# Two layers of a graph network on one core: scatter-adds over three copies of the sums instead of four

## The chip, the cores and the metric

One core of a Trainium2 chip runs the kernel. The metric is device time in microseconds (us). The kernel before took 5875.28 us, the median of three runs (5871.48 to 5880.36).

## What is computed

The graph has 6250 nodes with 160 features each and 200000 edges, sorted by their destination. Both layers have the same form:

```python
h = relu(layernorm(x))                  # per node
s, v = maps of h                        # 64 scalars, 32 vectors of 3 per node
w = relu(edge_attr_64 @ W_fc1) @ W_fc2  # 224 weights per edge (silu in layer 1)
msg = products of w, s[node], v[node] and the edge's unit vector   # 480 per edge
agg = segment_sum(msg, other_node, num_segments=N)
x = x + gate(agg @ W_out + skip(h))
```

Layer 0 reads the node rows at `dst` and sums into the rows at `src`, which are in random order; layer 1 reads at `src` and sums at `dst`, which is sorted. All is float32.

## The kernel before

The program has six parts, one after the other, each in a block of its own that all engines enter and leave together: a setup, node stage 0, the edge stage of layer 0, node stage 1, the edge stage of layer 1, node stage 2.

**Node stages** (`node_phase`, L478) walk the nodes in 10 steps of 640. SyncE (SP) loads a step's rows two steps ahead (L523). In stages 1 and 2 VectorE (DVE) first adds up the copies of the sums (`summed`, L586): with four copies one add of 1920 elements per lane (L593) that folds copies 2 and 3 onto 0 and 1, and one of 960 (L599) that folds 1 onto 0. Then come the gate, the new x, layer norm, two transposes and the maps on TensorE (PE), and ScalarE (ACT) copies them out. Stage 0 and 1 store the layer's table of rows and put the skip term into copy 0 of that layer's sums. In stage 0 GpSimd (POOL) also fills copies 1 to 3 of layer 0's sums with zeros, six transfers of 812.5 KB per copy (L565 to L571). Stage 2 reads two copies where the keys are sorted, as they are here (`choose`, L509).

**The edge stage of layer 0** (`edge_phase`, L783) works through 200 groups of 8 tiles of 125 edges. Each group goes through the engines as a pipeline. The node rows needed are picked on PE from a small window of the table (`x_window`). DVE forms the messages (`half_products`, L1542: ten operations per half group), PE turns and maps them, DVE adds the vector part (`finish`, L1571: L1576 and L1579), PE sums edges of one tile that have the same key (`sum_pair`), ACT writes 8 output tiles of 125 x 192 (`sums_out`, L1420) and DVE the row number of each (`slots`, L1591, and `same_keys`, L1581). POOL then sends each tile with an indirect DMA that adds its rows onto those in HBM (`scatter`, L1077; the DMA itself is L1093). The output tiles have two buffers of 8: ACT overwrites a pair of tiles two groups later, once their scatters have landed (L1422, L1424).

**The order of the scatters** is by four copies of the sums. Two transfers that add onto the same rows must not overlap. Scatter j of a group goes to copy j % 4, and POOL waits, before it issues a scatter, for the landing of the fourth scatter before it (L1085 to L1091), which went to the same copy. So at most four are under way. POOL's sequencer passes this wait with the semaphore instruction at L1092, and the trace shows when. POOL has nothing else to do in this stage.

**SP's loads** in the same stage come in one bunch per group: the window (L975), the keys of the group broadcast over the lanes (500 KB, L954), the edge features (250 KB, L936), the rows' numbers (two of 125 KB, L963), and small ones.

**The edge stage of layer 1** takes the branch for sorted keys (`windows`), which has no scatters: SP stores one window per group into copy 1.

```python
                    if j >= ACCS:
                        pool.wait_ge(added[b][j - ACCS], (i + 1) * 16)
                    elif b:
                        pool.wait_ge(added[0][j + G - ACCS], (i + 1) * 16)
                    else:
                        if due(i):
                            pool.wait_ge(added[1][j + G - ACCS], i * 16)
                    pool.sem_inc(passed, 1)
```

Of the kernel before, what the change touches and what calls it, by code (L numbers as in the profile page):

```python
# [31 lines left out]
ALU = mybir.AluOpType  # L32
# [20 lines left out]
X_ROUNDS = ((4, 5), (6, 7), (0, 1), (2, 3))  # L53
NEAR = 64
QUARTER = 32
ACCS = 4
ACC_ROWS = NODES + 2 * P
LANES = 128
WINDOW = 128
# [30 lines left out]
def loop(engine, first, end, body, peel=1):  # L90

    for i in range(first, first + peel):
        body(i)
    with engine.Fori(first + peel, end) as i:
        body(i)


def exists(i):
# [8 lines left out]
def allocate(nc, ctx):  # L107
# [3 lines left out]
    def sb(name, shape, dt=FP32):  # L111
# [35 lines left out]
    k.rhat = nc.dram_tensor("rhat", [P, GROUPS * G * 3], FP32).ap()  # L147
    k.acc = [[nc.dram_tensor(f"acc{l}_{n}", [ACC_ROWS, OUT], FP32).ap() for n in range(ACCS)]
             for l in (0, 1)]
# [36 lines left out]

ZEROINGS = (ACCS - 1) * ZERO_PARTS + 1

# [289 lines left out]
def node_phase(nc, k, phase, x_in, x_out):  # L478
# [7 lines left out]
    with ctx:  # L486
# [22 lines left out]
        def choose(engine, program):  # L509

            if phase < 2:
                program(ACCS if combine else 0)
                return
# [59 lines left out]
        @block.vector  # L573
        def _(dve):
            tt = nc.vector.tensor_tensor

            def program(copies):
                done = 0

                def step(ins):  # L580
                    nonlocal done
                    done += 1
                    ins.then_inc(s.dve_step.semaphore, 1)
                    s.dve_step.reached(dve, done)

                def summed(n):  # L586

                    b, p = n % LOADS, lanes_of(n)
                    A, pre = acc[b][0:p, :, :, :], acc[b][0:p, 0, :, :]
                    s.loaded[b].reached(dve, 16 * (1 + copies) * (n // LOADS + 1))  # L590
                    if copies == 4:
                        both = A[:, 0:2, :, :].rearrange("p a t c -> p (a t c)")
                        step(tt(both, both, A[:, 2:4, :, :].rearrange("p a t c -> p (a t c)"), ALU.add))  # L593
                    if phase == 2:
                        step(tt(pre, pre, A[:, 1, :, :], ALU.add))  # L595
                        tt(pre, pre, bc(k.attr_c[0:p, n * NB:(n + 1) * NB], 2, OUT),  # L596
                           ALU.mult).then_inc(s.summed.semaphore, 1)
                    else:
                        tt(pre, pre, A[:, 1, :, :], ALU.add).then_inc(s.summed.semaphore, 1)  # L599

                def gated(n):

                    b, g, p = n % LOADS, gate[n % 2], lanes_of(n)
                    pre = acc[b][0:p, 0, :, :]
                    s.summed.reached(dve, n + 1)
                    s.gated.reached(dve, n + 1)
                    if n:
                        s.x1_ready.reached(dve, n)
                    tt(y[0:p, :, 0:S_CH], pre[:, :, 0:S_CH], g[0:p, :, 0:S_CH], ALU.mult)  # L609
                    step(tt(y[0:p, :, S_CH:CH].rearrange("p t (c m) -> p t c m", c=3),  # L610
                            pre[:, :, 96:OUT].rearrange("p t (c m) -> p t c m", c=3),
                            bc(g[0:p, :, S_CH:96], 2, 3), ALU.mult))
                    if n > 1:
                        s.x1_stored[n % 2].reached(dve, 16 * (n // 2))
                    tt(x1[n % 2][0:p, :, :], x[b][0:p, :, :], y[0:p, :, :], ALU.add).then_inc(s.x1_ready.semaphore, 1)  # L615

                def centred(n):

                    b, p = n % 2, lanes_of(n)
                    of = src[b if combine else n % LOADS][0:p, :, :]  # L620
                    if combine:
                        s.x1_ready.reached(dve, n + 1)
                    else:
                        s.loaded[n % LOADS].reached(dve, 16 * (n // LOADS + 1))
                    step(nc.vector.tensor_reduce(sum_x[0:p, :], of, AX.X, ALU.add))
                    step(nc.vector.tensor_scalar(mean[0:p, :], sum_x[0:p, :], 1.0 / CH, None, ALU.mult))
                    tt(cent[b][0:p, :, :], of, bc(mean[0:p, :], 2, CH), ALU.subtract).then_inc(s.centred.semaphore, 1)

                def spread(n):

                    b, p = n % 2, lanes_of(n)
                    s.squared.reached(dve, n + 1)
                    step(nc.vector.tensor_reduce(sum_sq[0:p, :], square[b][0:p, :, :], AX.X, ALU.add))
                    nc.vector.tensor_scalar(var[b][0:p, :], sum_sq[0:p, :], 1.0 / CH, 1e-5, ALU.mult,
                                            ALU.add).then_inc(s.var_ready.semaphore, 1)

                def normed(n):

                    b, p = n % 2, lanes_of(n)
                    s.std_ready.reached(dve, n + 1)  # L640
                    step(nc.vector.reciprocal(rstd[0:p, :], std[b][0:p, :]))
                    s.centred.reached(dve, n + 1)
                    if n > 1:
                        s.transposed.reached(dve, n - 1)
                    by = bc(rstd[0:p, :], 2, 128)
                    nc.vector.scalar_tensor_tensor(h_a[b][0:p, :, :], cent[b][0:p, :, 0:128], 0.0, by, ALU.max, ALU.mult)
                    nc.vector.scalar_tensor_tensor(
                        h_b[b][0:p, :].rearrange("p (t c) -> p t c", c=V_CH), cent[b][0:p, :, 128:CH], 0.0,
                        bc(rstd[0:p, :], 2, V_CH), ALU.max, ALU.mult).then_inc(s.normed.semaphore, 1)

                if combine:
                    summed(0)
                for n in range(STEP_COUNT + 1):
                    if combine and n + 1 < STEP_COUNT:
                        summed(n + 1)
                    if n < STEP_COUNT:
                        if combine:
                            gated(n)
                        if project:
                            centred(n)  # L660
                    if project and n:
                        normed(n - 1)
                    if project and n < STEP_COUNT:
                        spread(n)
                return done

            choose(dve, program)
# [97 lines left out]
    n = STEP_COUNT  # L765
# [17 lines left out]
def edge_phase(nc, k, layer, ef, idx, idx_rows, keycol, keys, vec, e0=None):  # L783
# [12 lines left out]
    with ctx:  # L796
# [89 lines left out]
        LAST = GROUPS // 2 - 1  # L886
# [38 lines left out]
        def _(sp):  # L925
            def program(x_window):
# [51 lines left out]
                def both(i, last=False):  # L978

                    part = i - 2 if layer == 0 and isinstance(i, int) else None  # L980
                    for b in (0, 1):
                        if part in range(ZERO_PARTS):
                            for copy in ((1,), () if x_window else (2, 3))[b]:
                                zero_part(sp, k, 1, copy, part)
                        if not (last and b):
                            load_early(*((i + 1, 0) if b else (i, 1)))
                        load_vectors(i, b)
                        if x_window and not last:
                            load_rows(i + 1, b)
                            load_window(i + 1, b)  # L990
                        if exists(before(i, b)[0]):
                            load_keys(i, b)
# [71 lines left out]
        def _(pool):  # L1064
            def program(x_window):
# [8 lines left out]
                        pool.wait_ge(messages[b], i * 2)  # L1074
                    pool.sem_inc(passed, 1)

                def scatter(i, b, j):  # L1077
                    if isinstance(i, int) and i + b + j == 0:
                        if layer == 0:
                            pool.wait_ge(k.zeroed[0], 16 * ZEROINGS)  # L1080
# [8 lines left out]
                    else:  # L1089
                        if due(i):  # L1090
                            pool.wait_ge(added[1][j + G - ACCS], i * 16)  # L1091
                    pool.sem_inc(passed, 1)  # L1092
                    pool.indirect_dma_start(k.acc[layer][j % ACCS],  # L1093
                                            bass.IndirectOffsetOnAxis(ap=slot[b][:, j:j + 1], axis=0),
                                            outs[b][:, j, :], None, compute_op=ALU.add).then_inc(added[b][j], 16)

                def scatters_alone(i):
                    for b in (0, 1):
                        for j in range(G):
                            scatter(i, b, j)  # L1100

                def both(i):
                    for b in (0, 1):
                        before_gathers(i, b)
                        for j in range(G):
                            gather(i, b, j)
                            if exists(i - 2):
                                scatter(i - 2, b, j)

                if x_window:  # L1110
                    loop(pool, 0, LAST + 1, scatters_alone)
                else:
                    loop(pool, 0, LAST + 1, both, peel=3)
                    for i in (LAST - 1, LAST):
                        scatters_alone(i)
                for b in (0, 1):
                    for j in range(G):
                        pool.wait_ge(added[b][j], (LAST + 1) * 16)
# [659 lines left out]
```

## Time and profile before

| | before |
|---|---|
| median of three runs | 5875.28 us |
| the profiled execution's own time | 5872.49 us |
| its span, first to last instruction | 5870.6 us |
| mean granted TensorE clock | 0.951 |
| PE, PEld busy | 87%, 72% |
| DVE, ACT, POOL busy | 72%, 50%, 73% |
| first and last scatter start (L1093) | 324.2, 3549.8 us |
| first instruction of node stage 1 on DVE | 3568.79 us |

All times within the trace are counted from the span's start. POOL's 73% are the scatters of layer 0 and the gathers of layer 1. A row of the timeline gives the start, the duration, the engine, the line, the operation, the tiles written and read, how many instructions it merges, and in brackets the idle time of the engine before it with what ended it. POOLq is POOL's sequencer, which handles waits ahead of the engine itself.

### The profile page before, as it was taken

The numbers are of one execution on the slowest core, as the hardware profiler recorded it, in microseconds if no ns is written. First come the engines' busy times: TensorE is split into PE (matmuls) and PEld (weight loads), VectorE is DVE, ScalarE is ACT, GpSimd is POOL, SyncE is SP. The second block draws the span as 40 slices with busy tenths as digits, with TensorE's granted clock in tenths as the row PEclk, the third lists the DMA queues.
The fourth block names the chain that finished last, engine by engine and source line by source line (L and its number), as shares of the span: only waits on it lengthen the run. The fifth ranks groups of instructions, "written<-read, shape, count | busy, mean of one in ns | idle before, by whom it ended". The sixth has DMA issues, their size and how long they took to land. (4 is left out here: it accounts for less than half of the span.)

```text
span 5870.6 us, 166023 instructions
## 1 busy us (share of the span) xinstructions
PE 5104.9 (87%) x54556; PEld 4208.3 (72%) x54556; DVE 4241.3 (72%) x9987; ACT 2921.7 (50%) x8715; POOL 4278.8 (73%) x3229
## 2 busy tenths in 40 slices
PE   2799999999999999999999994788888888888884
PEld 1488888888888888888888872466666666666663
DVE  5377777777777777777777765477676676776776
ACT  1277777777777777777777763222222222222221
POOL 0068888888888888888888881377777777777773
PEclk9599999999999999999999995699999999999997
DMA  5267676766766666666667667344444444444445
GB/s 186 78 130 129 118 118 117 120 119 120 119 118 117 117 118 118 117 118 118 120 120 119 119 97 221 93 102 101 100 103 100 100 102 100 101 102 100 101 101 164
DMA packets 669452, 683.37 MB, mean 116 GB/s; under 512 B 216418, under 2 KB 599946, under 8 KB 669394
## 3 DMA queue, kind: packets, MB, share of 16 engines
q0 software_dynamic: 309856, 303.73, 34.8%
q1 hardware_dynamic: 359284, 378.14, 22.3%
q10 hardware_dynamic: 254, 0.83, 0.0%
q8 instruction: 24, 0.39, 0.0%
q14 instruction: 34, 0.28, 0.0%
HBM read 457.05 MB, written 225.31 MB: 116 GB/s over the span
## 5 line engine op out<-in xcount | busy, mean ns | idle before, releaser
L1093 POOL DMA_INDIRECT acc<-e_outs,e_slot x1600 | 2736.4, 1710 | 709.0 <-issue 273.7
L1128 POOL DMA_INDIRECT e_xg<-table,e_idx x1600 | 1531.1, 957 | 704.8 <-issue 512.8
L1150 PE MATMUL psum<-fc,e_hid 64*125 64x224 f32 x3200 | 820.1, 377 | 78.0 <-ACT e_hid L1375 71.7
L1225 PE MATMUL psum<-e_mapped,e_same 125*125 125x194 f32 x3200 | 739.9, 353 | 11.5 <-ACT e_outs L1428 5.8
L1415 ACT ACTIVATE e_mapped<-psum 125x448 f32<-125x448 f32 x800 | 434.7, 543 | 545.8 <-PE psum L1213 545.8
L1150 PEld LDWEIGHTS psum<-fc,e_hid 64*125 64x125 f32 x3200 | 529.4, 184 | 226.0 <-issue 219.5
L1491 ACT ACTIVATE e_agg_sb<-psum 128x480 f32<-128x480 f32 x200 | 114.1, 570 | 1131.7 <-PE psum L1316 1113.4
L1225 PEld LDWEIGHTS psum<-e_mapped,e_same 125*125 125x125 f32 x3200 | 498.9, 186 | 239.7 <-issue 193.3
L1671 DVE TENSOR_TENSOR e_msg<-e_xg,psum 125x1024 f32<-125x1024 f32 x200 | 244.2, 1221 | 587.7 <-DMA e_xg<-table,e_idx 302.8
L1156 PE MATMUL psum<-e_xw,e_hot 64*125 64x160 f32 x3200 | 649.3, 323 | 0.0
L1199 PE MATMUL psum<-ident,e_msg 125*128 125x125 f32 (+1 forms) x4800 | 646.5, 270 | 0.0
L1299 PE MATMUL psum<-fc,e_hid 64*125 64x256 f32 x3200 | 443.6, 420 | 219.6 <-DVE e_msg L1680 219.6
L1554 DVE TENSOR_TENSOR e_msg<-e_wts,e_xg 125x256 f32<-125x256 f32 x400 | 168.4, 421 | 641.1 <-ACT e_xg L1399 641.1
L1199 PEld LDWEIGHTS psum<-ident,e_msg 125*128 125x128 f32 (+1 forms) x4800 | 548.3, 143 | 104.4 <-issue 104.4
L1408 ACT ACTIVATE e_turned<-psum 128x250 f32<-128x250 f32 x1600 | 617.8, 386 | 0.0
L1210 PE MATMUL psum<-out_s,e_turned 96*125 96x96 f32 x3200 | 613.7, 273 | 1.5 <-ACT e_turned L1408 1.5
L1213 PE MATMUL psum<-map_yz,e_turned 128*125 128x64 f32 x3200 | 612.3, 273 | 0.0
L1211 PE MATMUL psum<-map_q,e_turned 128*125 128x64 f32 x3200 | 569.7, 260 | 0.0
L1393 ACT ACTIVATE e_wts<-psum 125x448 f32<-125x448 f32 x800 | 434.6, 543 | 239.0 <-PE psum L1150 238.1
L1316 PE MATMUL psum<-e_msg,e_same 125*32 125x64 f32 (+2 forms) x22400 | 550.4, 255 | 1.2 <-DVE e_msg L1680 1.2
L1316 PEld LDWEIGHTS psum<-e_msg,e_same 125*32 125x32 f32 x22400 | 490.9, 111 | 79.6 <-issue 66.0
L1299 PEld LDWEIGHTS psum<-fc,e_hid 64*125 64x125 f32 x3200 | 350.3, 202 | 258.7 <-issue 244.4
(167 smaller groups left out, 10278.4 us busy)
## 6 DMA issues: line engine op xcount, KB each, us to landing
e_ef<-in_ef SPq DMA_DIRECT2D x400, 250.0 KB
e_keyrow<-in_src_row SPq DMA_DIRECT2D x200, 500.0 KB
e_row_of<-in_dst_row SPq DMA_DIRECT2D x400, 125.0 KB
nodes_acc<-acc SPq DMA_DIRECT2D x54, 480.0 KB, 6.8
acc<-e_outs,e_slot POOLq DMA_INDIRECT x1600, 3.8
e_xg<-table,e_idx POOLq DMA_INDIRECT x1600
acc<-e_win_outs SPq DMA_DIRECT2D x200, 96.0 KB
e_xw<-table SPq DMA_DIRECT2D x400, 40.0 KB
```

The costliest lines, as they stand in the source:

```text
L1093: pool.indirect_dma_start(k.acc[layer][j % ACCS], bass.IndirectOffsetOnAxis(ap=slot[b][:, j:j + 1], axis=0), outs[b][:, j, :], None, compu ...
L1128: pool.indirect_dma_start(xg[b][:, j, :], None, k.table[layer], bass.IndirectOffsetOnAxis(ap=idx_in[b][:, j:j + 1], axis=0)).then_inc(gath ...
L1150: return nc.tensor.matmul(w_ps[q % 2][0:P, j * WCOLS:(j + 1) * WCOLS], hid[b][half:half + 64, cols:cols + P], fc2[half:half + 64, 0:WCOLS] ...
L1156: return nc.tensor.matmul(x_ps[0:P, m * CH:(m + 1) * CH], hot[b][half:half + NEAR, cols:cols + P], xw[b][half:half + NEAR, :], start=True, ...
L1199: ins = nc.tensor.transpose(turned_ps[j][0:size, c * P:(c + 1) * P], msg[b][:, 2 * q + j, lo:lo + size], k.ident[0:P, 0:P])
L1210: nc.tensor.matmul(to[:, 0:96], turned[j][0:96, 0, :], out_s[:, :], start=True, stop=True)
L1211: nc.tensor.matmul(to[:, 96:160], turned[j][:, 1, :], k.map_q[layer][:, :], start=True, stop=True)
L1213: ins = nc.tensor.matmul(to[:, 160:224], turned[j][:, 2, :], k.map_yz[layer][:, :], start=True, stop=True)
L1225: ins = nc.tensor.matmul(sums_ps[0:P, j * SUMS:(j + 1) * SUMS], same[b][:, 2 * q + j, :], row, start=True, stop=True)
L1299: ins = nc.tensor.matmul(all_w_ps[0:P, col:col + SIGNED], hid[b][rows, t * P:(t + 1) * P], fc2[rows, :], start=True, stop=True)
L1316: ins = nc.tensor.matmul(agg_ps[QUARTER * q:QUARTER * (q + 1), to:to + cols], hots[b][:, 2 * q + t, comp, :], msg[b][:, 2 * q + t, of:of + ...
L1408: nc.scalar.activation(turned[j][:, 1:3, :].rearrange("c m e -> c (m e)"), turned_ps[j][:, P:3 * P], ACT.Copy).then_inc(turned_ready, 1)
```

## The change

`ACCS`, the number of copies, goes from 4 to 3. Eight tiles of a group are no multiple of three, so the copy is chosen by the scatter's number in the whole stage: (16 i + 8 b + j) % 3, with i the pair of groups and b the group in it. Since a copy must be known when the program is built, POOL's loop body is written out for three pairs of groups (48 scatters) rather than one (16). Each scatter waits for the third before it. Node stage 0 zeroes two copies, node stage 1 loads three and adds two times 960 elements. The sequence of the other engines in the edge stage is unchanged.

```diff
-ACCS = 4
+ACCS = 3
@@
+def loop_by_thirds(engine, end, body, peel):
+
+    for i in range(peel):
+        body(i, i % 3)
+    with engine.Fori(0, (end - peel) // 3) as n:
+        for u in range(3):
+            body(n * 3 + (peel + u), (peel + u) % 3)
@@ summed
-                    if copies == 4:
-                        both = A[:, 0:2, :, :].rearrange("p a t c -> p (a t c)")
-                        step(tt(both, both, A[:, 2:4, :, :].rearrange("p a t c -> p (a t c)"), ALU.add))
+                    if copies == 3:
+                        step(tt(pre, pre, A[:, 2, :, :], ALU.add))
@@ edge_phase, sync
-                            for copy in ((1,), () if x_window else (2, 3))[b]:
+                            for copy in ((1,), () if x_window else range(2, ACCS))[b]:
@@ edge_phase, gpsimd
-                def scatter(i, b, j):
+                def scatter(i, third, b, j):
+                    copy = (third + 2 * b + j) % ACCS
...
-                    pool.indirect_dma_start(k.acc[layer][j % ACCS],
+                    pool.indirect_dma_start(k.acc[layer][copy],
...
                 if x_window:
-                    loop(pool, 0, LAST + 1, scatters_alone)
+                    loop_by_thirds(pool, LAST + 1, scatters_alone, peel=1)
                 else:
-                    loop(pool, 0, LAST + 1, both, peel=3)
+                    loop_by_thirds(pool, LAST + 1, both, peel=4)
```

## Rows read from the trace of the kernel before

**Rows 1.** Busy time per engine: window, length, PE, PEld, DVE, ACT, POOL, clock, DMA, GB/s.
```profile
424.00:3424.00 3000.00, 2932.50 (x22661) 2489.13 (x22660) 2384.53 (x6318) 2201.49 (x6873) 2545.84 (x1487) 1.00 0.70 119
```
**Rows 2.** Timeline of POOL: fourth, seventh, eighth scatters of groups 100 to 105.
```profile
1947.35 1.76 POOL L1093 DMA_INDIRECT acc<-e_outs,e_slot  x1 [0.30 <-issue]
...
1953.48 1.89 POOL L1093 DMA_INDIRECT acc<-e_outs,e_slot  x1 [0.30 <-issue]
...
1963.39 1.76 POOL L1093 DMA_INDIRECT acc<-e_outs,e_slot  x1 [0.30 <-DMA acc<-e_outs,e_slot]
...
1969.53 1.89 POOL L1093 DMA_INDIRECT acc<-e_outs,e_slot  x1 [0.30 <-issue]
1971.72 1.76 POOL L1093 DMA_INDIRECT acc<-e_outs,e_slot  x1 [0.30 <-issue]
...
1995.69 1.76 POOL L1093 DMA_INDIRECT acc<-e_outs,e_slot  x1 [0.30 <-DMA acc<-e_outs,e_slot]
...
2011.96 1.75 POOL L1093 DMA_INDIRECT acc<-e_outs,e_slot  x1 [0.30 <-issue]
...
2028.00 1.76 POOL L1093 DMA_INDIRECT acc<-e_outs,e_slot  x1 [0.30 <-DMA acc<-e_outs,e_slot]
```
**Rows 3.** Line L1092 in five short windows: where POOL's sequencer passed the eighth scatter's wait.
```profile
L1092 POOLq EVENT_SEMAPHORE  x1: 17/17/17, 1952.8 to 1952.8; - x1
L1092 POOLq EVENT_SEMAPHORE  x1: 17/17/17, 1969.7 to 1969.7; - x1
L1092 POOLq EVENT_SEMAPHORE  x1: 17/17/17, 2001.1 to 2001.1; - x1
L1092 POOLq EVENT_SEMAPHORE  x1: 17/17/17, 2017.8 to 2017.8; - x1
L1092 POOLq EVENT_SEMAPHORE  x1: 17/17/17, 2034.1 to 2034.1; - x1
```
**Rows 4.** A scatter that was held: its timeline row and its wait at L1092.
```profile
357.23 1.54 POOL L1093 DMA_INDIRECT acc<-e_outs,e_slot  x1 [0.89 <-DMA acc<-e_outs,e_slot]
L1092 POOLq EVENT_SEMAPHORE  x1: 17/17/17, 356.5 to 356.5; - x1
```
**Rows 5.** Timeline of DVE around the seventh and eighth scatter of group 101.
```profile
1969.45 0.55 DVE L1567 TENSOR_TENSOR e_msg<-e_cross 125x384 f32<-125x384 f32 x1
1969.92 0.28 DVE L1569 TENSOR_TENSOR e_msg<-e_dd,e_wts 125x128 f32<-125x128 f32 x1
1970.13 0.95 DVE L1576 TENSOR_TENSOR e_by_e<-e_mapped,e_kept 125x768 f32<-125x768 f32 x1
1971.11 0.96 DVE L1579 TENSOR_TENSOR e_mapped<-e_mapped,e_by_e 125x768 f32<-125x768 f32 x1
...
1972.49 1.20 DVE L1587 TENSOR_TENSOR e_same<-e_keyrow,e_key 125x1000 f32<-125x1000 int32 x1
```
**Rows 6.** Timeline of ACT: tiles 2 and 3 of group 101's buffer are overwritten.
```profile
1976.89 0.17 ACT L1427 ACTIVATE e_mass<-psum 125x2 f32<-125x2 f32 x1
```
**Rows 7.** The stage's end: the last slots on DVE and the last scatter on POOL.
```profile
3525.22 0.28 DVE L1600 TENSOR_SCALAR e_slot<-e_move,trash 125x8 int32<-125x8 f32 x1
3549.82 1.54 POOL L1093 DMA_INDIRECT acc<-e_outs,e_slot  x1 [0.30 <-DMA acc<-e_outs,e_slot]
```
**Rows 8.** Timeline of DVE in node stage 1: the first adds, and two later steps.
```profile
3568.79 2.16 DVE L593 TENSOR_TENSOR nodes_acc<-nodes_acc 128x1920 f32<-128x1920 f32 x1 [43.30 <-DMA nodes_acc<-acc]
3570.99 1.16 DVE L599 TENSOR_TENSOR nodes_acc<-nodes_acc 128x960 f32<-128x960 f32 x1
...
3626.59 0.19 DVE L641 RECIPROCAL nodes_rstd<-nodes_std 128x5 f32<-128x5 f32 x1 [1.97 <-ACT nodes_std L691]
...
3639.93 0.19 DVE L641 RECIPROCAL nodes_rstd<-nodes_std 128x5 f32<-128x5 f32 x1 [1.97 <-ACT nodes_std L691]
```
**Rows 9.** Busy time per engine while node stage 1 starts (columns as in rows 1).
```profile
3560.00:3580.00 20.00, 0.00 (x0) 0.00 (x0) 8.61 (x8) 1.23 (x3) 0.00 (x0) 0.50 0.94 353
```
**Rows 10.** Timeline of DVE: the first instruction of node stage 0.
```profile
98.64 0.99 DVE L625 TENSOR_REDUCE nodes_sum_x<-nodes_x 128x5 f32<-128x800 f32 x1 [20.86 <-DMA nodes_x<-in_x]
```

More of the change, by code:

```diff
@@ L1092, in scatter, with scatters_alone, both @@
                     pool.sem_inc(passed, 1)
-                    pool.indirect_dma_start(k.acc[layer][j % ACCS],
+                    pool.indirect_dma_start(k.acc[layer][copy],
                                             bass.IndirectOffsetOnAxis(ap=slot[b][:, j:j + 1], axis=0),
                                             outs[b][:, j, :], None, compute_op=ALU.add).then_inc(added[b][j], 16)
-                def scatters_alone(i):
+                def scatters_alone(i, third):
                     for b in (0, 1):
                         for j in range(G):
-                            scatter(i, b, j)
-                def both(i):
+                            scatter(i, third, b, j)
+                def both(i, third):
                     for b in (0, 1):
@@ L1107, in both @@
                             if exists(i - 2):
-                                scatter(i - 2, b, j)
+                                scatter(i - 2, (third + 1) % 3, b, j)
                 if x_window:
-                    loop(pool, 0, LAST + 1, scatters_alone)
+                    loop_by_thirds(pool, LAST + 1, scatters_alone, peel=1)
                 else:
-                    loop(pool, 0, LAST + 1, both, peel=3)
+                    loop_by_thirds(pool, LAST + 1, both, peel=4)
                     for i in (LAST - 1, LAST):
-                        scatters_alone(i)
+                        scatters_alone(i, i % 3)
                 for b in (0, 1):
```

## The prediction

> **What bounds the kernel now.** I read the busy time by windows first, then the timeline of POOL over a few groups, then the moments at which POOL's sequencer passed its waits, and then DVE beside POOL.
>
> In 3000 us of layer 0's edge stage PE is busy for 2932.5 us (98%) at full clock, so PE sets the pace [rows 1]. But POOL is nearly as full: 1487 scatters take 2545.84 us, and before each stands a gap of 0.30 us [rows 1, 2], 446 us together: 2992 of 3000. One scatter per 2.02 us is 16.15 us per group of eight, in step with PE. The reader should see that POOL has no idle time but has soft time. Where nothing disturbs it a scatter takes 1.54 us [rows 7]; here the mean is 2545.84 / 1487 = 1.71 us. The surplus, 0.17 x 8 = 1.4 us per group, comes from DVE: a scatter that starts while DVE is in an operation lasts longer by the rest of that operation less about 0.13 us. The scatter at 1969.53 meets L1567, which ends at 1970.00: 0.47 - 0.13 = 0.34, and it takes 1.89. The one at 1971.72 meets L1579, which ends at 1972.07: 0.35 - 0.13 = 0.22, and it takes 1.76 [rows 2, 5]. Such a surplus swallows lateness: a scatter that comes later while the same operation runs ends at the same time.
>
> **How long a scatter is under way.** The wait of the eighth scatter passes when the fourth has landed. From the fourth's start to that moment it takes 5.45, 6.3, 5.4, 5.8 and 6.1 us in groups 100, 101, 103, 104 and 105 [rows 2, 3], on average 5.8. It is the fourth that meets SP's bunch of loads in the DMA queues. Where the landing really holds POOL, the next scatter starts 357.23 - 356.5 = 0.73 us after it [rows 4].
>
> **The change, part by part.**
>
> The wait for the third scatter back. No instruction is added in a group; the wait only moves one scatter closer. The seventh scatter now waits for the fourth. Today it starts 6.14 us after it (1963.39 to 1969.53) [rows 2]. It would have to start landing + 0.73 after it: 6.18, 7.03, 6.13, 6.53 and 6.83 us, so 0.04, 0.89, 0, 0.39 and 0.69 us late.
>
> What this lateness costs is read from rows 5, in group 101. Up to 0.34 us it costs nothing, since L1567 has held the scatter that long anyway. At 0.39 the scatter meets L1569, which ends 0.2 us after L1567: +0.2. From 1970.20 - 0.13 - 1969.53 = 0.54 us on it meets L1576, which ends at 1971.08, and is over at 1971.08 - 0.13 + 1.54 = 1972.49 instead of 1971.42: +1.07. The eighth then starts at 1972.79, within L1587 (until 1973.69), and ends at 1975.10 instead of 1973.48: +1.62, and so late does the next group begin. The five groups cost 0, 1.62, 0, 0.2 and 1.62 us: 0.69 us per group.
>
> Would POOL catch up? It can by its 1.4 us of soft time, if it then meets no long operation. But once late it meets the same bunch of loads with its third or second scatter, the same wait again, and other DVE operations. A group without any surplus, with one hold of 5.8 + 0.73 = 6.53 us over three scatters and five others at 1.845, takes 15.8 us; with today's surplus on the five, 6.53 + 10.1 = 16.6; with a long operation (1.07 instead of 0.34) in every group some 17.4. So the bounds are 0 (it settles a few us late) and 17.4 - 16.15 = 1.25 us per group, 250 us over 200 groups. I take what the five groups show, 0.69 x 200 = 138 us, because it is nearest to the rows and lies between 16.6 and 17.4.
>
> Who notices. ACT overwrites tiles 2 and 3 of group 101's buffer at 1976.89 [rows 6]; their later scatter landed at 1969.7 [rows 3]. So there are 7.2 us of room. At 0.7 us per group they are gone after about ten groups. Then ACT waits, and PE and DVE behind it: POOL sets the pace of all. At the stage's end POOL is last in any case (last slots at 3525.22, last scatter at 3549.82 [rows 7]), so node stage 1 begins later by all that POOL has lost. In that tail nothing disturbs the queues, scatters are issued every 1.845 us, and 3 x 1.845 = 5.5 us is more than an undisturbed scatter takes; no cost there.
>
> By the page "DMA: Bandwidth & Descriptors" of the Trainium skill (Anatomy of one DMA) a transfer from this queue takes about 2.0 us plus its bytes over 436 GB/s, an estimate of 2.2 us for 96 KB. By that the wait for the third back would never hold, and the change would cost nothing; rows 3, with 5.4 to 6.3 us under load, speak against it.
>
> Node stage 1. DVE's 2.16 us become one more add of 1.16 [rows 8], 1.0 us less per step; one load of 480 KB per step is gone, 1.4 us at 353 GB/s [rows 9]. From the third step on DVE stands waiting for ACT behind PE and a step takes 13.34 us (3626.59 to 3639.93) [rows 8], with PE at half clock (0.50 of full speed [rows 9]), so all this is hidden there; if that cover were gone, ten steps would give 10 to 14 us. It counts only before PE's first step: the two first steps land 2.8 us earlier and three steps are added up before PE starts, of which one is hidden in the landing. I take 2.8 + 2 = 5 us saved; bounds 1 and 14.
>
> Node stage 0. Six zeroings of 812.5 KB less. DVE waits for a load only once, and starts at 98.64 [rows 10]; behind it all is paced by PE. Taken as 0, at best 1 us.
>
> POOL's loop. A third as many jumps, over a body three times as long; the gaps of rows 2 are 0.30 us throughout. Taken as 0; if each of 33 jumps had to fetch code for 0.3 us, 10 us, part of the loss above.
>
> Other stages: layer 1 has no scatters, node stage 2 reads two copies as before. Nothing.
>
> **The sum** is made against the profiled execution, 5872.5 us, which lies 2.8 us below the median: 5872.5 + 138 - 5 = 6005.5, so 6006 us.
>
> **The rivals.** (A) The lateness settles: after one slip POOL finds a place among DVE's operations where the surplus falls by as much as the hold costs, since 15.8 is below 16.15. Then only the node stage counts: 5872.5 - 5 = 5868 us, not slower. Its place is the seventh scatter of each group; it decides if the mean hold stays below 6.14 + 0.34 = 6.48 us, and the mean in rows 2 and 3 is 6.53. For it: the soft time of 1.4 us. Against it: two of five groups are well over the limit, and the long operations L1576, L1579 and L1587 fill 3 us of the 16.
>
> (B) PE loses more than POOL's delay: with ACT held at different tiles the bunch of loads moves and two scatters of a group are held, or each group meets a long operation: 17.4 us, 5872.5 + 250 - 5 = 6117 us. For it: from then on DVE and POOL are coupled both ways.
>
> (C) Node stage 1 is bound by its loads, not by PE, and gives 14 us, with nothing lost in the edge stage: 5859 us, faster. Against it: the steady 13.34 us per step with DVE waiting.
>
> (D) The change does not do what it says, as where POOL's sequencer would run so late that four were never under way. Then nothing changes in the edge stage, which is A again.
>
> **Chances.** My forecast, a loss of 60 to 190 us: 0.60. B: 0.13. A with D: 0.15. C: 0.05. The rest, 0.07, is a small loss of 12 to 60 us. About 0.2% (12 us) is what a measurement of this kernel can tell from no change. So slower by more than that 0.80, within it 0.15, faster 0.05. The forecast's own range is 5930 to 6060. The range is 5866 to 6105: it takes in A and leaves out C and most of B.
>
> **What would show it.** Right: POOL's idle time before scatters, ended by the landing of another, grows from next to nothing to several tens of us, in gaps of 0.2 to 1 us at the scatter two or three behind SP's bunch; ACT waits at the first operation of `sums_out` for a scatter in most groups; PE's share of the stage falls from 98% to about 94%, with the same work; a group takes some 16.8 us; the stage ends some 138 us later; in node stage 1 PE starts 5 us sooner after DVE's first add could begin, and a step still takes 13.3 us. Wrong: POOL's scatters keep a distance of 16.15 us per group and start a constant time behind the slots. The size is wrong if the group's time lies near 16.3 or 17.4 us.

## The result, and the profile after

The changed kernel takes 6023.02 us (median of four runs, 6002.66 to 6039.41) against 5877.78 us for the kernel before in the same comparison: ratio 1.0247, 95% interval 1.0214 to 1.0280. The forecast was 6006 us, with slower at 0.80. The profiled execution took 6019.82 us at a span of 6018.0, 147.3 us more than that of before.

First the stage as a whole, by windows (columns as in [rows 1]):

```profile
424.00:3424.00 3000.00, 2844.45 (x21636) 2390.62 (x21635) 2283.11 (x6025) 2054.35 (x6561) 2468.11 (x1420) 0.99 0.67 113
```

PE's share has gone from 97.8% [rows 1] to 94.8%, at a mean granted clock of 0.99 instead of 1.00. 1420 scatters fit into 3000 us where 1487 did: 16.9 us per group instead of 16.14. The counts of instructions on PE, DVE, ACT and POOL all fall by 4.5 to 4.6%, so the engines wait for one another. For whom, the list of waits from 424 to 3400 us says (engine, line, what was waited for, us in total, times, longest):

```profile
ACT e_mass L1436 <- DMA acc<-e_outs,e_slot: 522.0, 471, 5.1
POOL acc L1102 <- DMA acc<-e_outs,e_slot: 285.0, 724, 2.4
POOL acc L1102 <- issue: 243.4, 684, 3.0
```

In the trace of before the same stretch has no wait of ACT for a landing in this list. Now ACT waits 471 times to overwrite output tiles whose scatters have not landed. The second row must be read with care, since each scatter has a gap of 0.30 us in any case: 724 of these are 220 us, and the rest is real. The longest in this stretch was 0.3 us before; now it is 2.4.

Here are four scatters in a row of the changed kernel, from the sixth of group 100 to the first of group 101:

```profile
2035.14 1.62 POOL L1102 DMA_INDIRECT acc<-e_outs,e_slot  x1 [0.30 <-DMA acc<-e_outs,e_slot]
2037.06 1.54 POOL L1102 DMA_INDIRECT acc<-e_outs,e_slot  x1 [0.30 <-DMA acc<-e_outs,e_slot]
2038.91 1.81 POOL L1102 DMA_INDIRECT acc<-e_outs,e_slot  x1 [0.30 <-issue]
2041.59 1.68 POOL L1102 DMA_INDIRECT acc<-e_outs,e_slot  x1 [0.86 <-issue]
```

The fourth of them starts 6.45 us after the first, with a gap of 0.86 us: it was held by that scatter's landing. The profile puts the gap down to "issue", since the landing came during it. The held scatter is the first of a group, not the seventh. In the whole stage some 170 scatters are held so, and all but nine of them are the first, second or third of a group. POOL has come late, and the loads now meet other scatters. How late, the start of a group's first scatter shows beside the operation that wrote its slots:

```profile
341.88 0.23 DVE L1609 TENSOR_SCALAR e_slot<-e_move,trash 125x8 int32<-125x8 f32 x1
344.97 1.54 POOL L1102 DMA_INDIRECT acc<-e_outs,e_slot  x1 [0.30 <-issue]
...
357.94 0.23 DVE L1609 TENSOR_SCALAR e_slot<-e_move,trash 125x8 int32<-125x8 f32 x1
363.09 1.86 POOL L1102 DMA_INDIRECT acc<-e_outs,e_slot  x1 [0.30 <-issue]
...
406.57 0.23 DVE L1609 TENSOR_SCALAR e_slot<-e_move,trash 125x8 int32<-125x8 f32 x1
415.77 1.69 POOL L1102 DMA_INDIRECT acc<-e_outs,e_slot  x1 [0.30 <-DMA acc<-e_outs,e_slot]
...
2010.57 0.23 DVE L1609 TENSOR_SCALAR e_slot<-e_move,trash 125x8 int32<-125x8 f32 x1
2025.35 1.89 POOL L1102 DMA_INDIRECT acc<-e_outs,e_slot  x1 [0.30 <-DMA acc<-e_outs,e_slot]
```

The lag, from the end of the slots to the first scatter, is 2.9, 4.9, 9.0 and 14.6 us in groups 1, 2, 5 and 100. In the kernel before it was 1.2 us in nearly all 200 groups. It grows by some 2 us in most groups until ACT is held, reaches 16 us in group 7, and stays between 8 and 15 us from group 20 on.

Last, the end of the stage and the start of node stage 1:

```profile
3698.24 1.54 POOL L1102 DMA_INDIRECT acc<-e_outs,e_slot  x1 [0.30 <-DMA acc<-e_outs,e_slot]
```

```profile
3716.30 1.16 DVE L601 TENSOR_TENSOR nodes_acc<-nodes_acc 128x960 f32<-128x960 f32 x1 [42.38 <-DMA nodes_acc<-acc]
3717.49 1.16 DVE L607 TENSOR_TENSOR nodes_acc<-nodes_acc 128x960 f32<-128x960 f32 x1
```

```profile
3737.43 1.33 PE L756 MATMUL psum<-ident,nodes_h_a 128*128 128x128 f32 x5 [66.58 <-DVE nodes_h_b L655]
3750.77 1.33 PE L756 MATMUL psum<-ident,nodes_h_a 128*128 128x128 f32 x5
```

and PE's first step of the same stage in the kernel before:

```profile
3593.08 1.33 PE L748 MATMUL psum<-ident,nodes_h_a 128*128 128x128 f32 x5 [70.59 <-DVE nodes_h_b L647]
```

**Where the 147.3 us came from.** The last scatter starts at 3698.24 instead of 3549.82 [rows 7], 148.4 us later; 2.7 of these lie before the first scatter (326.9 instead of 324.2 us). From the last scatter to PE's first step it is 39.2 us instead of 43.3, so 4.1 us are won. A step still takes 13.34 us. The remaining 3 us are in the later parts of the program: in the trace of before, one step of node stage 1 took 11.57 us, as the granted clock stood at full speed for 3.4 us of it, and here none does (1.8 us).

**Inside POOL** the costliest groups of the page give the account (busy us, mean ns, idle us before them):

```profile
L1102 POOL DMA_INDIRECT acc<-e_outs,e_slot x1600 | 2772.6, 1733 | 824.6 <-DMA acc<-e_outs,e_slot 329.7
```

```profile
L1093 POOL DMA_INDIRECT acc<-e_outs,e_slot x1600 | 2736.4, 1710 | 709.0 <-issue 273.7
```

The scatters take 36 us more, and the idle time before them has grown by 116 us, of which 6 lie before the very first scatter. So about 0.55 us per group is idle time, nearly all of it holding, and 0.18 us is longer scatters. Together that is 0.73 us per group, 146 us, which is the 148.4 less the 2.7 us above; nothing is left over for PE's slightly lower clock.

### The profile page after: what moved, and what is told of

Same layout as the page of the kernel before. It is cut to its first block and busy times, and to the rows that moved or that the text cites. A ratio compares the mean times of both kernels' runs of the same rounds, so it can differ in the third digit from the quotient of the medians.

```text
span 6018.0 us, 165809 instructions
## 1 busy us (share of the span) xinstructions
PE 5165.0 (86%) x54556; PEld 4228.5 (70%) x54556; DVE 4241.3 (70%) x9987; ACT 2873.9 (48%) x8715; POOL 4311.5 (72%) x3223
## 5 line engine op out<-in xcount | busy, mean ns | idle before, releaser
L1102 POOL DMA_INDIRECT acc<-e_outs,e_slot x1600 | 2772.6, 1733 | 824.6 <-DMA acc<-e_outs,e_slot 329.7
L1159 PEld LDWEIGHTS psum<-fc,e_hid 64*125 64x125 f32 x3200 | 534.0, 186 | 261.5 <-issue 254.8
L1563 DVE TENSOR_TENSOR e_msg<-e_wts,e_xg 125x256 f32<-125x256 f32 x400 | 169.0, 422 | 751.7 <-ACT e_xg L1408 751.7
L1219 PEld LDWEIGHTS psum<-out_s,e_turned 96*125 96x125 f32 x3200 | 516.1, 188 | 53.2 <-ACT e_turned L1417 51.6
```

What stands on the lines that cost most here:

```text
L1102: pool.indirect_dma_start(k.acc[layer][copy], bass.IndirectOffsetOnAxis(ap=slot[b][:, j:j + 1], axis=0), outs[b][:, j, :], None, compute_o ...
L1159: return nc.tensor.matmul(w_ps[q % 2][0:P, j * WCOLS:(j + 1) * WCOLS], hid[b][half:half + 64, cols:cols + P], fc2[half:half + 64, 0:WCOLS] ...
L1219: nc.tensor.matmul(to[:, 0:96], turned[j][0:96, 0, :], out_s[:, :], start=True, stop=True)
```

## The experiments

Three theories stood at the start. **Distance**: waiting for the third scatter back holds POOL where a landing is late. **Loop**: POOL's loop body, three times as long, costs it. **Copies**: adds onto three copies are slower than onto four. A second question was where in the group the loss arises, since the prediction charged it to the seventh scatter.

**1. The wait alone (e1).** The kernel before with its four copies and its loop:

```diff
-                    if j >= ACCS:
-                        pool.wait_ge(added[b][j - ACCS], (i + 1) * 16)
...
+                    for back in (3,):
+                        if j >= back:
+                            pool.wait_ge(added[b][j - back], (i + 1) * 16)
...
```

Expected: 

> The kernel before, four copies and its short loop, with each scatter waiting for the third before it instead of the fourth. Theory (the distance of the wait costs the time): a group takes 16.8 us as in the changed kernel, so 6027 us, 4 us above the changed kernel's 6023 since node stage 1 keeps its four copies; ratio to before 1.02 to 1.03. Rival L (POOL's longer loop body costs it): as before, 5876 us. Rival C (three copies instead of four cost it, by adds onto the same rows following closer): as before, 5876 us.

Measured: 6004.04 us, ratio 1.0214 (1.0197 to 1.0231): clearly slower than before, though the interval lies on both sides of 2%. PE's share is that of the changed kernel, and a group takes 17.0 us in the profiled run:

```profile
424.00:3424.00 3000.00, 2840.68 (x21539) 2380.18 (x21539) 2272.21 (x6002) 2034.90 (x6533) 2465.88 (x1413) 0.99 0.67 113
```

The wait alone brings nearly all of the loss, 129 of 145 us. That it came out 19 us below the changed kernel, and not 4 above, lies within the spread of these runs (5989.94 to 6036.06; the profiled one was the slowest). So three copies are not needed for the loss; a share of some 20 us for them could hide in that spread.

**2. The loop alone (e2).** `loop_by_thirds` in the kernel before, with copy and wait as before.

Expected: 

> The kernel before with POOL's loop written out for three pairs of groups, nothing else. Theory: no change, 5876 us; at most one short gap per turn of the loop, which POOL's soft time takes up. Rival L: most of the loss, 5950 to 6023 us. Rival C: no change.

Measured: 5871.87 us, ratio 0.9996 (0.9986 to 1.0005). The loop costs nothing, and that theory is out.

**3. and 4. Which scatter (e3, e4).** The kernel before, with the wait for the third back added to that for the fourth, in e3 only for the seventh scatter of a group, in e4 for all but the seventh:

```diff
+                    for back in ((4, 3) if j == 6 else (4,)):      # e3
+                    for back in ((4,) if j == 6 else (4, 3)):      # e4
```

Expected of e3: 

> The kernel before; only the seventh scatter of a group waits for the third before it as well as for the fourth. The prediction charged the whole loss to this place (0.69 us per group, 138 us), and rival A had POOL settle a few us late. If the loss stays with the seventh scatter: about 6010 us. If what counts is that POOL is held wherever it has slipped to (from the first lags of the changed trace: 1.0, 2.9, 4.9, 7.1, 9.0 us over five groups, then held at the first to third scatter): once late, the seventh is past the bunch of loads and held no more, POOL settles 3 to 5 us late, and the time is within 10 us of 5876.

Measured: 5874.53 us, ratio 1.0002 (0.9993 to 1.0012).

Expected of e4: 

> The kernel before; all scatters but the seventh wait for the third before them as well as for the fourth. If the loss sits at the seventh scatter: about 5876 us. If POOL is held wherever it is: after some groups a late landing at another place lets it slip, and from then on it is held at the first three scatters of the next group, where the changed kernel's trace has 157 of its 166 holds; some 5990 to 6015 us.

Measured: 6014.54 us, ratio 1.0238 (1.0214 to 1.0262).

These two decide where the prediction was off. In e3 the lag rises as forecast and then stands still. Its groups 2, 5 and 100:

```profile
358.11 0.23 DVE L1601 TENSOR_SCALAR e_slot<-e_move,trash 125x8 int32<-125x8 f32 x1
363.17 1.54 POOL L1094 DMA_INDIRECT acc<-e_outs,e_slot  x1 [0.30 <-issue]
...
406.71 0.23 DVE L1601 TENSOR_SCALAR e_slot<-e_move,trash 125x8 int32<-125x8 f32 x1
411.87 1.67 POOL L1094 DMA_INDIRECT acc<-e_outs,e_slot  x1 [0.30 <-DMA acc<-e_outs,e_slot]
...
1941.18 0.23 DVE L1601 TENSOR_SCALAR e_slot<-e_move,trash 125x8 int32<-125x8 f32 x1
1946.33 1.86 POOL L1094 DMA_INDIRECT acc<-e_outs,e_slot  x1 [0.30 <-DMA acc<-e_outs,e_slot]
```

The lag is 4.8, 4.9 and 4.9 us. Nearly 5 us late, the seventh scatter no longer follows the one that the loads have hit, so it is not held: the slowest landing has moved from the fourth scatter of a group to the second, where its median is 5.6 us, and the fourth's is 3.8. A lag that stands still costs nothing, because ACT needs the tiles 7 us later than they land [rows 3, 6]. In e4 the seventh is free, and POOL slips all the same (lags of 3.1, 9.0 and 11.2 us in groups 2, 5 and 100). So the loss belongs to no single place. What e3 has, and e4 and the changed kernel have not, is a lag at which POOL is no longer held.

**5. More of it (e5).** Each scatter waits for the second before it.

Expected: 

> The kernel before, four copies, each scatter waiting for the second before it. Theory: a scatter every (landing + 0.73) / 2. With the landings of the trace of before by place in the group (3.5, 3.5, 4.0, 5.7, 4.9, 3.8, 3.9, 3.7, mean 4.13 us) that is 2.43 us, 19.4 us per group instead of 16.15, so 5876 + 660 = 6536 us, and more where a late start meets a long DVE operation: 6500 to 6700 us. If the loss came from anything but the distance of the wait: no more than the 6004 us of the third-back kernel.

Measured: 6626.91 us, one run. The dose and its size fit: 751 us, where 660 were worked out from landings. The other 91 us were to come from DVE, and did not: the 1600 scatters take 2624.9 us in all, 111 less than before. It is all waiting; why it is more than the median landings give is not shown. A stretch of its timeline shows POOL held at most scatters:

```profile
2001.12 1.54 POOL L1094 DMA_INDIRECT acc<-e_outs,e_slot  x1 [0.30 <-issue]
2005.76 1.66 POOL L1094 DMA_INDIRECT acc<-e_outs,e_slot  x1 [3.10 <-DMA acc<-e_outs,e_slot]
2007.72 1.89 POOL L1094 DMA_INDIRECT acc<-e_outs,e_slot  x1 [0.30 <-issue]
2010.21 1.55 POOL L1094 DMA_INDIRECT acc<-e_outs,e_slot  x1 [0.60 <-issue]
```

**6. and 7. Fewer bytes beside the scatters (e6, e7).** From the fourth group on, layer 0's edge features are loaded for 16 lanes of 128 and the row numbers for 2 x 16 of 2 x 64. The other lanes keep what an earlier group left, so the result leaves out most of the new edges' features and rows; the scatters and all instructions stay.

```diff
-                    sp.dma_start(ef_in[b][:, :], ef[bass.ds(g * 128, 128), :]).then_inc(features[b], 16)
+                    few = 16 if layer == 0 and due(g, 4) else 128
+                    sp.dma_start(ef_in[b][0:few, :], ef[bass.ds(g * 128, few), :]).then_inc(features[b], 16)
...
```

Expected of e6, three copies: 

> The changed kernel, but from the fourth group on layer 0's edge features and row numbers are loaded for 16 lanes instead of 128 and 32 instead of 128 (the other lanes keep what an earlier group left, so layer 0's weights and rows are those of other edges; all instructions and the scatters stay). SP's bunch falls from 1.0 MB per group to some 0.6 MB. Theory (it is SP's bunch that makes landings late enough to hold POOL): landings stay below 5.5 us, POOL is hardly held, and the time is that of before less node stage 1's 4 us, 5865 to 5880 us. Rival S (a scatter into the third copy back is slow by itself, whatever else is in the queues): still above 5980 us.

Expected of e7, four copies: 

> The control: the kernel before with the same lighter loads. PE sets its pace, so no change: 5866 to 5880 us. If lighter loads speed up the kernel in another way, this one gains as well, and the difference between the two is what counts: theory, 0 to 8 us in favour of three copies; rival S, over 100 us against them.

Measured: e6 5895.52 us, ratio 1.0036 (1.0024 to 1.0049); e7 5873.79 us, 0.9998 (0.9988 to 1.0007). With some 0.4 of the bunch's 1.1 MB gone, three copies lose 22 us against their control instead of 145. That is the theory's direction and most of its size, but the number was missed: 5865 to 5880 was expected. The lag still rises to 11 us over the first ten groups, and ACT still waits:

```profile
ACT e_mass L1438 <- DMA acc<-e_outs,e_slot: 246.0, 445, 2.5
```

**8. Node stage 1 alone (e8).** Four copies in the edge stage, three loaded and added; the result leaves out the sums in copy 3:

```diff
-                program(ACCS if combine else 0)
+                program(3 if combine else 0)
...
+                    if copies == 3:
+                        step(tt(pre, pre, A[:, 2, :, :], ALU.add))
```

Expected: 

> The kernel before, but node stage 1 loads and adds only copies 0 to 2 (the sums in copy 3 are left out of the result). From the prediction: PE's first step in node stage 1 starts 5 us sooner after the last scatter, a step still takes 13.34 us, so 4 to 5 us less, 5871 us. If the stage were bound by its loads: 14 us less.

Measured: 5868.29 us, ratio 0.9988 (0.9978 to 0.9997). That is 8 us less than before, of which the profile shows 5.3: from the last scatter (3550.69) to PE's first step it is 38.0 us instead of 43.3, and the steps stay at 13.34 us:

```profile
3588.67 1.33 PE L750 MATMUL psum<-ident,nodes_h_a 128*128 128x128 f32 x5 [65.39 <-DVE nodes_h_b L649]
3602.01 1.33 PE L750 MATMUL psum<-ident,nodes_h_a 128*128 128x128 f32 x5
```

**9. to 12. The same bytes, packed otherwise.** In e9 and e10 the keys are loaded ahead of the row numbers and the window:

```diff
+                        if exists(before(i, b)[0]):
+                            load_keys(i, b)
                         if x_window and not last:
                             load_rows(i + 1, b)
                             load_window(i + 1, b)
-                        if exists(before(i, b)[0]):
-                            load_keys(i, b)
```

Expected of e9, three copies: 

> The changed kernel with SP's loads in another order: the keys of a group (500 KB) are loaded ahead of the next group's row numbers and window rather than behind them. Their wait has been met by then, so they should go out some 3 us earlier, apart from the edge features and row numbers (500 KB). Theory: the same bytes in two smaller bunches; landings of 4.7 us as with the lighter loads instead of 5.6, most of the loss gone: 5870 to 5910 us. If the order makes no difference to the landings (the queues stay as full): above 5980 us.

Expected of e10, four copies: 

> The kernel before with the same order of SP's loads: PE sets the pace and has its data in time either way, so 5870 to 5880 us, no change. It is the control for the run with three copies; if the order lets three copies keep up, that run should be 0 to 5 us below this one.

Measured: e9 6167.84 us, ratio 1.0494 (1.0480 to 1.0508); e10 5878.93 us, 1.0005 (0.9996 to 1.0014). The expectation of e9 was wrong by its sign. I had taken the keys' own wait for what kept them back. It is the window's wait, on which SP stands in order from 1960.5 to 1971.3 us, that opens the bunch; the keys now go out behind the features, and all but the window within 3.4 us:

```profile
1973.66 0.33 SPq L944 DMA_DIRECT2D e_ef<-in_ef  x1
1974.24 0.31 SPq L952 DMA_DIRECT2D e_vec<-rhat  x1
1974.75 0.35 SPq L962 DMA_DIRECT2D e_keyrow<-in_src_row  x1
1975.29 0.29 SPq L963 DMA_DIRECT2D e_key<-in_src_col  x1
1975.87 1.17 SPq L971 DMA_DIRECT2D e_row_of<-in_dst_row  x2
```

In the changed kernel the same loads, keys first, take 3.8 us:

```profile
1967.76 0.44 SPq L962 DMA_DIRECT2D e_keyrow<-in_src_row  x1
...
1970.45 1.16 SPq L971 DMA_DIRECT2D e_row_of<-in_dst_row  x2
```

So e9 did not split the bunch; it put its loads in another order, 0.4 us closer together. The slowest landing became slower with it, and the loss doubled. Which of the two made it slower, the order or the closeness, is not shown. The control says what a slow landing costs by itself: with four copies e10 has landings of 6.3 us at the slowest place in the group (5.7 before) and loses nothing. The next two kernels cut the bunch in two. SP waits for DVE's messages of the group before, ahead of features, vectors and row numbers:

```diff
                         if not (last and b):
+                            past = before(i, b)
+                            if layer == 0 and due(past[0], 1):
+                                sp.wait_ge(messages[past[1]], past[0] * 2 + 2)
+                                sp.sem_inc(went_on, 1)
                             load_early(*((i + 1, 0) if b else (i, 1)))
```

Expected of e11, three copies: 

> The changed kernel with SP's bunch cut in two: before it loads the edge features, vectors and row numbers (0.5 MB) SP waits until DVE has finished the messages of the group before, some 5 us after window and keys (0.6 MB) went out. All bytes and all work stay. Theory: it is how tightly SP's bytes are packed that makes a landing late; the latest median landing falls from 5.6 us to 4.7 us as with the lighter loads (e6), POOL is held little, and the time is 5870 to 5905 us. If only the amount of bytes counts: still above 5980 us.

Expected of e12, four copies: 

> The same cut in the kernel before, as a control: PE sets the pace, 5870 to 5880 us, unless the later loads come too late for PE or DVE, which would show in both kernels alike.

Measured: e11 5891.85 us, ratio 1.0028 (1.0017 to 1.0040); e12 5868.96 us, 0.9993 (0.9984 to 1.0002). SP's issues in e11 lie in two bunches:

```profile
1968.65 0.44 SPq L962 DMA_DIRECT2D e_keyrow<-in_src_row  x1
1969.28 0.32 SPq L963 DMA_DIRECT2D e_key<-in_src_col  x1
1975.96 0.34 SPq L944 DMA_DIRECT2D e_ef<-in_ef  x1
1976.54 0.29 SPq L952 DMA_DIRECT2D e_vec<-rhat  x1
1977.12 1.14 SPq L971 DMA_DIRECT2D e_row_of<-in_dst_row  x2
```

Between them lie 6.4 us. With every byte kept, and a wait of SP added, the loss falls from 145 us to 19 over the kernel before, or 23 over its control. The wait also moves half of the loads to a later time; that this by itself matters is not ruled out. The time a scatter takes from its start to its last landing event, as the median over the groups at the place in the group where it is longest, goes with the loss of the kernels with three copies: 6.0 us in e9 (289 us over its control e10), 5.6 us in the changed kernel (145 over before), 4.7 us in e6 (22 over its control), 4.4 us in e11 (23 over its control).

No version with the whole result is clearly faster than the kernel before. Spread loads with four copies (e12) come nearest, with an interval that holds 1; e8 lies just below 1, and leaves out copy 3.

## Why the prediction was right, and where not

**What bounds the kernel** held. PE sets the pace, and POOL's soft time takes up lateness: e2 and e3 run with lags of 3.1 and 4.9 us at the time of before.

**The landings and the step of 0.73 us** held. The fourth scatter's landing, 5.8 us in five groups, has a mean of 5.76 over the steady groups of the trace of before, and e3's and the changed kernel's slowest median is 5.6. In the changed kernel scatters held by a landing start 0.76 to 0.78 us after its last event; the prediction counted from the moment at which POOL's sequencer passed.

**The cost at the seventh scatter** is the step that failed. It charged 0.69 us per group to that place, and let "the same wait again" with other scatters stand for the rest. e3 shows that this place by itself costs 0: rival A was right about it, POOL settles at 4.9 us. e4 shows that the other places cost 140 us without it. The measured price per group, 145.7 us of longer stage over 200 groups, is 0.73 us, close to 0.69. But the forecast reached it from the wrong place, and that agreement is luck. So was the sample: group 102 was left out, whose landing of 5.4 us costs nothing by the same steps, and the same steps over 185 groups of the trace of before give an estimate of 0.43 us per group, not 0.69. The bounds of 0 and 1.25 us were what the rows could carry. The split was off as well: I had 0.4 us of lateness by the landings, of which a part vanishes in the surplus, and long DVE operations for the rest; measured were 0.55 us of holding and 0.18 us of longer scatters.

**Who notices** held: ACT waited, and PE and DVE behind it. The pace did not: the lag rose to 9 us in five groups, about 2 us in most of them, where ten groups at 0.7 us were forecast for 7 us. PE's share was forecast at 94% and came out at 94.8%. The tail costs nothing: from the last slots (3673.63) to the last scatter it is 24.6 us, as before [rows 7].

**The rival by a fixed landing time.** An undisturbed scatter takes 3.5 us from the start of its instruction, 1.54 of them in the instruction, which leaves about 2.0. By 3.5 us the change would have been free. Beside SP's loads the slowest median was 5.6 us, and the loss came from this difference. The estimate of 2.2 us from the page "DMA: Bandwidth & Descriptors" of the Trainium skill (Anatomy of one DMA) is near the 2.0 us behind the instruction, and below the 3.5 us and the 5.6 us from its start.

**Node stage 1** was sized at 5 us; 4.1 us were measured in the changed kernel and 5.3 us in e8, both from the last scatter to PE's first step. The first add came 0.9 us sooner after the last scatter, not 1.4. Rival C (bound by its loads, 14 us) is out: a step stays at 13.34 us.

**POOL's loop and node stage 0** at 0 held: e2 for the one, and for the other a first scatter 2.7 us later in the changed kernel, 1.0 later in e8, which zeroes as before, so no gain shows.

**Rival B** (17.4 us per group) was not reached, but e9 with 17.6 us per group shows that this region is reached when the landings are slower still.

## What to carry to other kernels

The depth of a chain of transfers that wait for one another should cover the slowest landing of the chain under its real neighbours, not the median over all: with d under way, d times the issue interval should exceed that landing plus the step to the next start. Here, with a scatter every 2.02 us, four under way give 8.1 us, enough for e10's 6.3 + 0.77; three give 6.1 us, too little for the changed kernel's 5.6 + 0.77. Where it falls short now and then, look whether the issuer can come to rest at a lag where it is safe, and how much lag the buffers allow before others wait; one hold per group is free if it moves POOL past the disturbance, and the same hold at every place is not. Before giving a chain more depth or copies, look at how tightly the neighbouring loads are issued: a wait that cut one bunch into two won back over 120 of 145 us.

## What the runs showed of the hardware

- A scatter's landing goes with what other loads move beside it at the time, and not with their bytes per group alone. The slowest median was 5.6 us beside 1.1 MB per group in one bunch, 4.7 us beside 0.7 MB in one bunch, and 4.4 us beside 1.1 MB in two bunches 6.4 us apart.
- A scatter that starts during a DVE operation lasts longer by the rest of that operation less 0.13 us. In the kernel before this gives the duration of more than 99 of 100 scatters within 0.04 us. In the changed kernel some 90 of the 1600 depart from it. Most are longer, by 0.8 us (46 of them), 1.3 or 1.7; about 30 are shorter, mostly by 0.2 to 0.3 us, where a scatter starts close to the change from one operation to the next. One of the longer:

```profile
2056.12 3.10 POOL L1102 DMA_INDIRECT acc<-e_outs,e_slot  x1 [0.31 <-issue]
```

```profile
2055.98 0.55 DVE L1564 TENSOR_TENSOR e_d<-e_xg,e_vec 125x384 f32<-125x384 f32 x1
...
2057.25 0.55 DVE L1567 TENSOR_TENSOR e_msg<-e_xg,e_wts 125x384 f32<-125x384 f32 x1
```

By the rule it would have taken 1.54 + 0.28 = 1.82 us. DVE works on without a gap behind this operation, and the scatter ends as if it had met the third one behind it, L1567: 2057.80 - 0.13 + 1.54 = 2059.21, and it ends at 2059.22. All 53 scatters that are longer by 0.8, 1.3 or 1.7 us start in L1563 to L1565 and fit the end of L1567 within 0.02 us. Why others that start in the same lines do not last so long is open. These 53 add some 47 us, more than the 36 us by which all scatters together became longer.
